# Attention scores in 64-query windows of two heads, with the softmax read from PSUM

**Profile.** One profiled execution on the slowest core, in us unless ns is written; L12 is line 12 of the kernel. 1 busy time (PEld: TensorE's weight loads), 2 busy tenths in 40 slices (PEclk: granted clock), 3 DMA queues, 4 the chain that ended last, 5 costly groups with the idle time before them and its releaser, 6 DMA issues.

```text
span 1564.6 us, 27263 instructions
## 1 busy us (share of the span) xinstructions
PE 1510.8 (97%) x7561; PEld 1247.8 (80%) x7561; DVE 1143.0 (73%) x1809; ACT 923.4 (59%) x2323; POOL 868.2 (55%) x892
## 2 busy tenths in 40 slices
PE   7999999999999999978999999999999999988998
PEld 3478888888888888866788888888888888867887
DVE  5587787878777878787787868787878778775432
ACT  4575666666666666565665656565657666654431
POOL 1356465655555646566665655555565656674422
PEclk9899999999999999999999999999999999999999
DMA  8210101101010101022310202020201011131001
GB/s 282 62 48 21 47 20 33 34 27 40 27 40 27 40 27 40 7 74 61 101 42 9 59 0 60 7 60 7 60 7 47 20 47 34 34 102 34 28 28 54
DMA packets 75083, 70.28 MB, mean 45 GB/s; under 512 B 4888, under 2 KB 54048, under 8 KB 75040
## 3 DMA queue, kind: packets, MB, share of 16 engines
q1 hardware_dynamic: 73328, 65.55, 13.8%
q10 hardware_dynamic: 1072, 2.10, 0.4%
q0 software_dynamic: 640, 2.10, 0.3%
HBM read 63.45 MB, written 6.29 MB: 45 GB/s over the span
## 4 chain that ended last, share of the span: by engine, by line
PE 65%; DVE 11%; issue 10%; POOL 6%; ACT 5%; DMA 1%; DVEq 0%; ACTq 0%; POOLq 0%; SPq 0%
PE pP L269 8%; PE pP L271 8%; PE pP L270 8%; PE pOp L269 6%; PE pOp L271 6%; PE pOp L270 6%; PE pS L269 3%; PE pS L271 3%; PE pS L270 3%; POOL pm L1222 3%; PE pAv L269 3%; PE pAv L270 3%; PE pAv L271 3%; PE pTr L279 3%; DVE wp L992 2%
## 5 line engine op out<-in xcount | busy, mean ns | idle before, releaser
L1222 POOL TENSOR_SCALAR_AFFINE_SELECT pm<-pT 128x512 fp32r<-128x512 f32 x480 | 390.4, 846 | 500.1 <-DVE pT L859 500.1
L269 PE MATMUL pP<-hT,wp 128*128 128x512 f32 x768 | 313.6, 408 | 2.6 <-ACT rB L635 1.5
L271 PE MATMUL pP<-hT,wp 128*128 128x512 f32 x768 | 302.4, 394 | 0.0
L270 PE MATMUL pP<-hT,wp 128*128 128x512 f32 x768 | 301.1, 392 | 0.0
L624 ACT ACTIVATE pr<-pr,nb 128x128 f32<-128x128 f32 x512 | 199.7, 393 | 82.3 <-DVE nb L874 79.9
L1235 POOL TENSOR_TENSOR rB<-rB,tab 128x512 f32<-128x512 f32 x160 | 224.5, 1415 | 30.3 <-ACT rB L635 30.1
L269 PE MATMUL pOp<-wos,oT 128*128 128x512 f32 x512 | 203.8, 398 | 11.9 <-DVE oT L854 10.9
L270 PE MATMUL pOp<-wos,oT 128*128 128x512 f32 x512 | 202.4, 395 | 0.0
L271 PE MATMUL pOp<-wos,oT 128*128 128x512 f32 x512 | 202.3, 395 | 0.0
L884 DVE TENSOR_TENSOR rA<-pP,tab 128x512 f32<-128x512 f32 x160 | 110.1, 689 | 121.6 <-ACT rB L635 121.6
L617 ACT COPY pr<-pS 128x512 f32<-128x512 f32 x128 | 75.0, 586 | 171.4 <-PE pS L271 170.6
(11 more groups left out here) (174 smaller groups left out, 3155.6 us busy)
## 6 DMA issues: line engine op xcount, KB each, us to landing
st<-in_L_attn_wq_dram SPq DMA_DIRECT2D x64, 256.0 KB, 3.8
st<-in_L_attn_wo_dram SPq DMA_DIRECT2D x64, 256.0 KB, 2.8
xin<-in_L_attn_x_dram SPq DMA_DIRECT2D x32, 256.0 KB, 3.0
st<-in_L_attn_wk_dram SPq DMA_DIRECT2D x16, 256.0 KB, 2.6
wm<-in_L_wmod_dram SPq DMA_DIRECT2D x4, 1024.0 KB, 9.0
st<-in_L_attn_wv_dram SPq DMA_DIRECT2D x16, 256.0 KB, 2.7
out_dram<-st SPq DMA_DIRECT2D x16, 256.0 KB, 2.0
st<-in_L_ffn_w_dram SPq DMA_DIRECT2D x12, 256.0 KB, 3.3
```

The source lines that it names most:

```text
L269: nc.tensor.matmul(o, hi_l, hi_r, start=start, stop=False, skip_group_check=True)
L270: nc.tensor.matmul(o, hi_l, lo_r, start=False, stop=False, skip_group_check=True)
L271: return nc.tensor.matmul(o, lo_l, hi_r, start=False, stop=stop, skip_group_check=True)
L1222: last = nc.gpsimd.affine_select(out=pm[:, own, part], in_=pT[:, part], compare_op=op, fill=0.0, base=0, pattern=[[0, G], [sign, P]], chan ...
```

**Timings so far.**

| what | value |
|---|---|
| median of three runs | 1562.42 us |
| span of the profiled execution | 1564.6 us |
| TensorE matmul busy | 1510.8 us (97%) |
| TensorE weight load busy | 1247.8 us (80%) |
| VectorE busy | 1143.0 us (73%) |
| ScalarE busy | 923.4 us (59%) |
| GpSimd busy | 868.2 us (55%) |
| TensorE's share of the chain that ended last | 65% |

**Reference program.**

```python
h = _layernorm(x) * (1 + ca) + sa
q = _rope((h @ wq).reshape(B, S, 32, 128)); k = _rope((h @ wk).reshape(B, S, 8, 128)); v = ...
scores = jnp.einsum('bqhgd,bshd->bhgqs', qg, k) * sm_scale
allowed = (j <= i) & (j > i - 128)
attn = jax.nn.softmax(jnp.where(allowed, scores, neg), axis=-1)
x = x + ga * (jnp.einsum('bhgqs,bshd->bqhgd', attn, v).reshape(B, S, 4096) @ wo)
h = _layernorm(x) * (1 + cb) + sb
x12 = h @ w12.T + b12
x = x + gb * ((silu(x12[..., :512]) * x12[..., 512:]) @ w3.T + b3)
```

**Change tried.** The four heads' 128 queries are regrouped in `qT` into 64-query blocks of all heads, so that the weights of a score matmul are 64 queries of two heads, side by side. The keys that 64 queries see span 192 columns, which is what a matmul now streams (in the first unit of a step 64 or 128). There are four windows in `pS` in place of four heads, and still twelve matmuls in a unit. The copy of the own tile is gone: VectorE swaps only the two 64-column triangles in PSUM, reduces from PSUM, and ScalarE exponentiates from PSUM into `pr`. In the first unit of a step two memsets fill the missing keys. The next unit's scores now wait for the exponentials (`u_exp`). Transposes and the writes of rotated queries place the new order by strided addresses.

```diff
@@ -186,6 +185,19 @@
         ROW_BLOCK = [0, 1, 2, 5, 3, 4]
         row_banks = [bank[0:B, :] for bank in (pTr, pAv, pOp, pAv, pTr, pOp)]
         gate_banks = [pAv[:], pOp[:], pXx[:], pAv[:]]
+
+        def window(a, hp):
+
+            return 512 * a + 256 * hp
+
+        def halves(first, step, width):
+
+            return bass.AP(pS, first, [[1024, P], [512 + step, 2], [256, 2], [1, width]])
+
+        def blocks(q, part):
+
+            return q[:, part].rearrange("p h q -> p (h q)").rearrange("p (t h q) -> p t h q", t=2 * CH, h=G)
+
         block = ctx.enter_context(nc.Block())
 
 
...
@@ -275,8 +287,10 @@
                 f.wait(u_norm, PER_U, u + 1)
                 f.wait(u_phi, PER_U, u)
                 f.wait(u_plo, PER_U, u)
-                for h in range(G):
-                    last = nc.tensor.transpose(pTr[:, h * P:(h + 1) * P], pr[:, u % 2, h, :], ident[:])
+                for i in range(G):
+                    last = nc.tensor.transpose(
+                        pTr[:].rearrange("p (h a q) -> p a h q", h=G, a=2)[:, i // 2, 2 * (i % 2):2 * (i % 2) + 2, :],
+                        pr[:, u % 2, i, :], ident[:].rearrange("p (h q) -> p h q", h=2))
                 last.then_inc(u_trans, 1)
 
             def scores(f, u, b):
...
@@ -286,14 +300,16 @@
                     pe.wait_ge(j_done, turn_job("Q3") + 1)
                 else:
                     f.wait(j_done, PER_J, jbase(b) - 1 + (6 if t >= CH else 0) + PER_J * (u // NT))
-                f.wait(u_merge, PER_U, u)
+                f.wait(u_exp, PER_U, u)
                 q = qT[t // CH]
-                qs = slice((t % CH) * P, (t % CH + 1) * P)
-                lo = 0 if t else P
-                ks = slice(t * P - P + lo, t * P + P)
-                for h in range(G):
-                    last = mm3(pS[:, h * 256 + lo:(h + 1) * 256], q[:, 0, h, qs], q[:, 1, h, qs],
-                               kv[:, 0, 0, ks], kv[:, 1, 0, ks], True, True)
+                for a in range(2):
+                    lo = 0 if t else P - 64 * a
+                    ks = slice(t * P - P + 64 * a + lo, t * P + 64 * a + 64)
+                    for hp in range(2):
+                        at = window(a, hp)
+                        q_hi, q_lo = (blocks(q, i)[:, 2 * (t % CH) + a, 2 * hp:2 * hp + 2, :].rearrange(
+                            "p h q -> p (h q)") for i in range(2))
+                        last = mm3(pS[:, at + lo:at + 192], q_hi, q_lo, kv[:, 0, 0, ks], kv[:, 1, 0, ks], True, True)
                 last.then_inc(u_scores, 1)
 
             def p_times_v(f, u, b):
...
@@ -611,19 +627,14 @@
                 f.wait(u_mask, PER_U, u)
                 nc.scalar.copy(pT[:, 0].rearrange("p h q -> p (h q)"), pTr[:]).then_inc(u_phi, 1)
 
-            def own_tile(f, u):
-                f.wait(u_scores, PER_U, u + 1)
-                f.wait(u_trans, PER_U, u - 1)
-                nc.scalar.copy(pr[:, u % 2], pS[:].rearrange("p (h a k) -> p h a k", h=G, a=2)[:, :, 1, :]
-                               ).then_inc(u_own, 1)
-
             def exps(f, u):
                 f.wait(u_nbias, PER_U, u + 1)
-                f.wait(u_norm, PER_U, u - 1)
-                for h in range(G):
-                    last = nc.scalar.activation(pr[:, u % 2, h, :], pr[:, u % 2, h, :], ACT.Exp,
-                                                bias=nb[:, u % 2, h:h + 1], scale=SCALE,
-                                                accum_out=sums[:, u % 2, h:h + 1])
+                f.wait(u_trans, PER_U, u - 1)
+                for i in range(G):
+                    at = window(i // 2, i % 2) + 64 * (i // 2)
+                    last = nc.scalar.activation(pr[:, u % 2, i, :], pS[:, at:at + P], ACT.Exp,
+                                                bias=nb[:, u % 2, i:i + 1], scale=SCALE,
+                                                accum_out=sums[:, u % 2, i:i + 1])
                 last.then_inc(u_exp, 1)
 
             def swap(f, j):
...
@@ -636,8 +647,12 @@
 
             def rope_hi(f, name, ch, j, r):
                 f.wait(r_sum, PER_R, r)
-                dst = kv[:, 0, 0, ch * CT:(ch + 1) * CT] if name == "K" else qT[ch][:, 0, SLOT[name] - 1, :]
-                nc.scalar.copy(dst, rA[:, j % 3, :]).then_inc(r_hi, 1)
+                if name == "K":
+                    dst, src = kv[:, 0, 0, ch * CT:(ch + 1) * CT], rA[:, j % 3, :]
+                else:
+                    dst = blocks(qT[ch], 0)[:, :, SLOT[name] - 1, :]
+                    src = rA[:, j % 3, :].rearrange("p (t q) -> p t q", q=64)
+                nc.scalar.copy(dst, src).then_inc(r_hi, 1)
 
             def v_copy(f, j):
                 f.wait(j_pe, PER_J, j + 1)
...
@@ -711,9 +726,9 @@
                     split_weight(f, dst[0], k, k % 5)
 
             def unit_step(f, u, b, jobs, prev=True, prev2=True, split=True):
-                own_tile(f, u)
                 if u == 2:
 
+                    f.wait(u_scores, PER_U, u + 1)
                     splits(f, u, b)
                 if prev2:
                     result_hi(f, u - 2)
...
@@ -860,16 +875,21 @@
                                         pT[:, 0].rearrange("p h q -> p (h q)"), ALU.subtract).then_inc(u_plo, 1)
 
             def merge(f, u):
-                f.wait(u_own, PER_U, u + 1)
+                f.wait(u_scores, PER_U, u + 1)
                 f.stand()
-                before = pS[:].rearrange("p (h a k) -> p h a k", h=G, a=2)[:, :, 0, :]
                 if u % NT == 0:
-                    before = lowest[:].unsqueeze(1).to_broadcast([P, G, P])
-                nc.vector.copy_predicated(pr[:, u % 2], older[:].unsqueeze(1).to_broadcast([P, G, P]), before
-                                          ).then_inc(u_merge, 1)
+
+                    nc.vector.memset(pS[:, 0:512].rearrange("p (h k) -> p h k", h=2)[:, :, 0:P], LOWEST)
+                    nc.vector.memset(pS[:, 512:1024].rearrange("p (h k) -> p h k", h=2)[:, :, 0:64], LOWEST
+                                     ).then_inc(u_fill, 1)
+                    f.wait(u_fill, 1, u // NT + 1)
+                    f.stand()
+
+                nc.vector.copy_predicated(halves(0, P, 64), swapped[:].unsqueeze(2).to_broadcast([P, 2, 2, 64]),
+                                          halves(P, -P, 64)).then_inc(u_merge, 1)
                 f.wait(u_merge, PER_U, u + 1)
-                nc.vector.tensor_reduce(mx[:, u % 2, :], pr[:, u % 2], AX.X, ALU.max, negate=True
-                                        ).then_inc(u_max, 1)
+                nc.vector.tensor_reduce(mx[:, u % 2, :].rearrange("p (a h) -> p a h", a=2), halves(0, 64, P),
+                                        AX.X, ALU.max, negate=True).then_inc(u_max, 1)
                 f.wait(u_max, PER_U, u + 1)
                 nc.vector.tensor_scalar(nb[:, u % 2, :], mx[:, u % 2, :], SCALE, None, ALU.mult
                                         ).then_inc(u_nbias, 1)
...
@@ -892,9 +912,13 @@
 
             def rope_lo(f, name, ch, j, r):
                 f.wait(r_hi, PER_R, r)
-                dst, hi = ((kv[:, i, 0, ch * CT:(ch + 1) * CT] if name == "K" else qT[ch][:, i, SLOT[name] - 1, :])
-                           for i in (1, 0))
-                nc.vector.tensor_tensor(dst, rA[:, j % 3, :], hi, ALU.subtract).then_inc(j_done, 1)
+                if name == "K":
+                    src = rA[:, j % 3, :]
+                    dst, hi = (kv[:, i, 0, ch * CT:(ch + 1) * CT] for i in (1, 0))
+                else:
+                    src = rA[:, j % 3, :].rearrange("p (t q) -> p t q", q=64)
+                    dst, hi = (blocks(qT[ch], i)[:, :, SLOT[name] - 1, :] for i in (1, 0))
+                nc.vector.tensor_tensor(dst, src, hi, ALU.subtract).then_inc(j_done, 1)
 
             def v_lo(f, ch, v):
 
...
@@ -1020,7 +1044,10 @@
             nc.vector.tensor_tensor(csil[:].rearrange("p k b -> p b k"),
                                     pXx[:, 0:B * KT].rearrange("p (b k) -> p b k", b=B), cT[:, 1], ALU.mult
                                     ).then_inc(s_cdve, 1)
-            nc.vector.tensor_copy(older[:], rA[:, 2, 0:P]).then_inc(s_cdve, 1)
+            for a in range(2):
+                nc.vector.tensor_copy(swapped[0:64, a, :], rA[0:64, 2, P * a:P * a + 64])
+                nc.vector.tensor_copy(swapped[64:128, a, :], rA[64:128, 2, P * a + 64:P * a + P]
+                                      ).then_inc(s_cdve, 1)
 
             f0 = Frame(dve, 0)
             for L in range(4):
```

More of the change, by code:

```diff
@@ L120, in adaln_block @@
         ident = sb("ident", [P, P], F32)
-        lowest = sb("lowest", [P, P], F32)
-        older = sb("older", [P, P], U8)
+        swapped = sb("swapped", [P, 2, 64], U8)
         modT = sb("modT", [P, 4, KT, B], F32)
@@ L158, in adaln_block @@
             "s_cT", "s_cact", "s_cdve", "s_row", "s_rowc", "s_mod", "s_modT", "s_gdve", "s_gate", "s_bc"))
-        (u_scores, u_own, u_merge, u_max, u_nbias, u_exp, u_rsum, u_norm, u_trans, u_phi, u_plo, u_mask, u_av,
```

(20 more changed lines are left out.)

**After the run.** Change in run time: -1.1%.

The changed kernel takes 1546.05 us (median of four runs, 1544.42 to 1547.18), against 1562.41 us before: a ratio of 0.989, with a 95% interval of 0.9878 to 0.9902. That is 16.4 us less, where 10.8 us were forecast.

A forecast was written before the change was run, and what follows sets the result against it. TensorE's matmuls were taken to bound the attention. From 1562.41 us, 10.8 us saved by shorter score matmuls in 112 units, and nothing from 16 first units or from relieving other engines, gave 1551.6 us, range 1545 to 1560 us.

The forecast's parts named there:

- Half the columns save only 7%; a floor of weight load and matmul: Score matmuls: 0.119 us each at 256 columns, 0.111 at 128, read as a floor per load-matmul pair, expected at 192.
- Dearer short streams: Score matmuls: short float32r streams cost 0.111/128 us a column, 0.167 us at 192; about 1621 us; any slowdown had chance 0.12.
- 112 units x 12 x 0.008 us = 10.8 us: Twelve score matmuls in each of 112 units fall from 0.119 to 0.111 us: 10.8 us saved; 16 first units save nothing.
- Work taken from ScalarE and VectorE is worth nothing by itself: Middle of the attention: TensorE, busy 79.71 of 80 us, bounds; relieving VectorE (62.04) and ScalarE (50.29) gains nothing by itself.
- The new wait should not bind: Next scores' wait for exponentials: in a tight unit these ended 2.0 us ahead before and would end earlier; no cost expected.

**Why the gain was foreseen, and why it was larger.**

The kernel was forecast at 1551.6 us and took 1546.05 us. The main cause of the gain is two things of like size, both of which shorten TensorE's path. Streaming 192 keys in a score matmul in place of 256 is worth 6.6 us: with 256 streamed again and the rest as changed, the kernel took 1552.64 us. Halving the elements that VectorE merges is worth 6.9 us: with the merge over all 512 elements of a row and the rest as changed, it took 1552.92 us. With both undone it took 1558.88 us. That the time fell into the range of 1545 to 1560 us is in part luck: the stream gave some 4 us less than was counted, and the merge 6.9 us that had been put at nothing.

- **"Half the columns save only 7%; a floor of weight load and matmul" held.** The 192-column matmuls stand 0.110 us apart, as those of 64 and 128 columns do (0.112 and 0.113), against 0.119 at 256. With weights of 64 columns in two of every three score matmuls, the distance fell to 0.095 us at the same 192 columns. The loads shortened from 188 to 138 and 135 ns, so the floor comes from the weights' width (or from the rows of PSUM written, which were halved with it and were not tested apart). The Trainium skill's page "TensorE: Matmul & The Clock Gate", section "LDWEIGHTS (loading the stationary operand)", has the load grow with the weights' columns, columns/1.2 in ns: 107 for 128 and 53 for 64. By that rule the difference would be 53 ns, an estimate, and the trace agrees with 50 to 53; the whole duration shown, 188 ns, it does not give.
- **"Dearer short streams", the rival at about 1621 us in which a column has a fixed price, fell** with the same distances: 192 columns cost 0.110 us, not 0.167.
- **"112 units x 12 x 0.008 us = 10.8 us" was mis-sized.** The distance was right, but the sum let every unit after a step's first keep what its twelve shorter score matmuls saved. In the seventh of a step's eight units TensorE came earlier and had to wait for GpSimd's masks again: 11.60 us with 192 columns, 11.47 us with 256. Measured, the shorter stream gave 6.6 us.
- **"Work taken from ScalarE and VectorE is worth nothing by itself" was the step that failed.** It holds for ScalarE: with its copy and the exponentials in SBUF put back at 192 columns, the kernel took 1546.66 us. It fails for VectorE, whose merge lies ahead of the split of the transposed probabilities and so ahead of GpSimd's 4 us of masks. In the seventh unit of a step the product of probabilities and values (`pAv`), which needs the masks, began 1.87 us after the scores before the change and 1.86 us with the merge alone put back at 256 columns, against 1.43 us with the short merge. VectorE comes late to the sixth unit's merge, after two splits of weights that take 3.5 us beside GpSimd's work where one alone takes 0.69; with 192 columns and the full merge, one step in which the two took 2.4 us did not wait. The argument took TensorE's 79.71 busy us in 80 as proof that it waits for nothing. But matmul ends are modelled, and a matmul is shown longer (0.28 us) than its distance to the next (0.119): the waits view gave 3.2 us to this wait over the whole kernel of before, where by the start of `pAv` the seventh units of 14 steps lost 5.5 us, mostly 0.44 us each in the first sequence and 0.37 in the second.
- **"The new wait should not bind" held**: the scores now wait for the exponentials, and in the tight sixth unit these end 2.5 us ahead of the next scores, where 2.0 us were left before.

Some 4 us remain. With both the stream and the merge as before, but scores in PSUM and queries regrouped, the kernel took 0.9972 of the time before (0.9962 to 0.9982), 2.8 to 5.9 us less. Its steps are 0.1 us shorter, and its last step and the turn between the sequences each take 1.3 to 1.4 us less than in a second trace of the kernel before. Which part of the change does this was not isolated and stays open.

**What to carry to other kernels.**

A busy share near one does not show that an engine waits for nothing: compare the distance between the same two operations in neighbouring units, since a wait can hide behind modelled ends. In a pipeline with in-order engines, ask of each shortened operation what stands behind it in its queue; the merge paid through the masks of another engine, which wait for the fourth operation behind it. Ask as well what stands ahead of it: where the splits of weights ended sooner, the same long merge cost nothing. And before a stream is shortened, look for a still shorter one in the same trace: it tells where the floor lies.

**What the runs showed of the hardware.**

Float32r matmuls with 128-column weights stand 0.110 to 0.113 us apart at 64, 128 and 192 streamed columns and 0.119 us apart at 256: at 192 columns and less the stream's length did not count. With 64-column weights in two of three, the mean distance was 0.095 us at 192 columns. A predicated copy over 512 elements of a row took 0.73 us into SBUF and 0.68 us within PSUM, over 256 elements 0.41 us, so its time follows the elements passed over, masked or not. A subtraction of two operands in SBUF over 512 elements (the split of weights) took 0.68 to 0.69 us on VectorE by itself and mostly 1.5 to 1.9 us beside an elementwise product on GpSimd.
